# Node tables in the first pass of a graph sort: comparisons one unit ahead, two wide products, four stores

**Profile.** How to read it: one execution, slowest core, us unless ns; L and a number is a source line. 1 busy time by engine, 2 the same in 40 slices (tenths; PEclk the granted TensorE clock), 3 DMA queues, 4 the chain that set the end, 5 groups by cost and what they waited for, 6 DMA issues and landing times.

```text
span 3517.4 us, 83900 instructions
## 1 busy us (share of the span) xinstructions
PE 3007.9 (86%) x17711; PEld 2364.6 (67%) x17711; DVE 3046.3 (87%) x6235; ACT 2877.3 (82%) x10551; POOL 2367.9 (67%) x2443
## 2 busy tenths in 40 slices
PE   7777777677774678999999999999999999999976
PEld 6566653333334677878778777777777777777764
DVE  6766679999983447999999999999999999999978
ACT  2455559999994667999999999999999999999975
POOL 1233336777775777777777777777777777777760
PEclk9999998988887999999999999999999999999998
DMA  3011111111117666666666666666666666666681
GB/s 147 19 39 39 39 37 46 51 51 50 51 51 196 181 180 177 174 178 171 171 174 172 171 172 171 171 171 171 171 173 170 172 173 174 171 173 173 170 136 21
DMA packets 272698, 465.95 MB, mean 132 GB/s; under 512 B 156777, under 2 KB 181821, under 8 KB 272317
## 3 DMA queue, kind: packets, MB, share of 16 engines
q0 software_dynamic: 122496, 419.30, 44.0%
q1 hardware_dynamic: 149949, 44.44, 5.4%
HBM read 414.61 MB, written 48.97 MB: 132 GB/s over the span
## 4 chain that ended last, share of the span: by engine, by line
DVE 25%; PE 25%; issue 22%; DVEq 9%; ACT 6%; POOL 6%; DMA 4%; ACTq 1%; SPq 1%; POOLq 0%
DVEq L1245 7%; PE psum L1592 5%; DVE space L1310 5%; POOL space L657 4%; PE psum L1593 4%; DVE space L1323 3%; PE psum L1595 3%; DVE space L1249 3%; PE psum L1629 2%; ACT xall L747 2%; DVE space L1255 2%; DVE space L1318 2%; DVE space L1266 2%; POOL edge_table L638 2%; DMA space<-node_table,space 2%
## 5 line engine op out<-in xcount | busy, mean ns | idle before, releaser
L657 POOL DMA_INDIRECT space<-node_table,space x1712 | 1816.5, 1061 | 562.9 <-issue 466.6
L1592 PE MATMUL psum<-space 128*128 128x192 f32 x3424 | 907.7, 347 | 209.8 <-DVE space L1266 209.7
L915 ACT ACTIVATE space<-psum,space 128x64 f32<-128x64 f32 x3136 | 712.4, 406 | 155.0 <-PE psum L1629 115.5
L1593 PE MATMUL psum<-space 128*128 128x160 f32 x3424 | 751.3, 301 | 0.0
L1592 PEld LDWEIGHTS psum<-space 128*128 128x128 f32 x3424 | 529.1, 193 | 299.4 <-DVE space L1249 210.3
L815 ACT ACTIVATE space<-space 128x160 f32<-128x160 f32 x1712 | 605.4, 459 | 141.7 <-DMA space<-node_table,space 117.1
L1595 PE MATMUL psum<-space 128*128 128x96 f32 x3424 | 616.7, 262 | 0.0
L1593 PEld LDWEIGHTS psum<-space 128*128 128x128 f32 x3424 | 610.1, 192 | 0.0
L1595 PEld LDWEIGHTS psum<-space 128*128 128x128 f32 x3424 | 563.9, 192 | 0.0
L829 ACT ACTIVATE space<-iota,space 128x128 f32<-128x128 f32 x1712 | 554.9, 423 | 0.0
L638 POOL DMA_INDIRECT edge_table<-xall x404 | 393.8, 975 | 139.4 <-issue 95.0
(11 more groups left out here) (250 smaller groups left out, 4826.4 us busy)
## 6 DMA issues: line engine op xcount, KB each, us to landing
space<-node_table,space POOLq DMA_INDIRECT x1712
node_table<-space SPq DMA_DIRECT2D x48, 224.0 KB
edge_table<-space SPq DMA_DIRECT2D x8, 888.0 KB, 18.8
space<-edge_table SPq DMA_DIRECT2D x428, 16.0 KB
edge_table<-xall POOLq DMA_INDIRECT x404, 2.2
space<-in_x_dram SPq DMA_DIRECT2D x49, 80.0 KB, 1.8
xall<-in_x_dram SPq DMA_DIRECT2D x1, 3840.0 KB
out_dram<-space SPq DMA_DIRECT2D x49, 66.2 KB
```

Source lines behind the costliest of these rows:

```text
L657: g.indirect_dma_start(out=feat[r][:, j, :], out_offset=None, in_=nodes, in_offset=bass.IndirectOffsetOnAxis(ap=col_of[r][:, j:j + 1].bitc ...
L915: last = a.activation(prod_ss[h][:, :, n2 * (BANK // S) + k], psum[:, n % SRING, k * S:(k + 1) * S], ACT.Copy, scale=agg0[p][:, at:at + 1])
L1592: t.matmul(to, hot[r][:, j, :], feat[r][:, j, 0:SUMS], start=(n == 0), stop=False, skip_group_check=True)
L1593: t.matmul(to[:, 0:D], hot[r][:, j, :], feat[r][:, j, DIST_AT:DIST_AT + D], start=False, stop=False, skip_group_check=True)
```

**Timings so far.**

| what | before |
|---|---|
| median of 3 executions | 3525.77 us |
| the profiled execution's own time | 3519.18 us |
| its span in the profile | 3517.4 us |
| busy share of the span: TensorE, VectorE, ScalarE, GpSimd | 86%, 87%, 82%, 67% |
| granted TensorE clock, mean | 0.964 of full |
| first copy of node products on ScalarE starts | 141.0 us |
| last copy of node products on ScalarE starts | 517.8 us |
| ScalarE idle ahead of these 49 copies, released by the last product | 128.0 us, 48 times |
| the same, released by a store to the node table | 2.4 us, once |
| piece of the chain of waits that the first store to the node table takes | 6.12 us, from 141.57 |

**Task.**

```python
row, col = (edge_index[0], edge_index[1])
r_vec, dist = edge_attr_tensor[:, :3], edge_attr_tensor[:, 3:4]
xj = node_features[col]
s, v = xj[:, :64], xj[:, 64:].reshape(e, 32, 3)
m0 = s @ Wm_ss * dist * INV8 + jnp.einsum('eui,ei->eu', v, r_vec) @ Wm_vv * (INV_SQRT3 * INV_SQRT32)
m1 = (s @ Wm_sv)[:, :, None] * r_vec[:, None, :] * INV8 + jnp.einsum('eui,uw->ewi', v, Wm_vs) * dist[:, :, None] * INV_SQRT32
m0 = m0 + s @ Lm_s * INV8
m1 = m1 + jnp.einsum('eui,uw->ewi', v, Lm_v) * INV_SQRT32
agg = jax.ops.segment_sum(jnp.concatenate([m0, m1.reshape(e, 96)], axis=-1), row, num_segments=n)
...
x = _layernorm(x + node_features + upd, axis=-1)
```

**Patch.** ScalarE makes the four comparisons of unit u+1 at the start of unit u, ahead of that unit's copies for the nodes (unit 0's stand ahead of the loop); before, it made those of unit u itself, two ahead of the copy of the products and two behind it. The five node products per block (64, 64, 32, 192 and 96 columns, each to its place in the row) become two (160 and 288 columns), whose columns therefore stand in another order in PSUM and `node_row`. The store puts them in place by four transfers, with pieces of 256, 128, 768 and 384 bytes, where one transfer wrote rows of 1792 bytes.

```diff
--- before.py
+++ after.py
@@ -99,6 +99,7 @@
 
     table = nc.dram_tensor("edge_table", (ALL_RUNS, W), F32, kind="Internal").ap()
     nodes = nc.dram_tensor("node_table", (N, NODE), F32, kind="Internal").ap()
+    nodes_s = bass.AP(tensor=nodes.tensor, offset=0, ap=[[NODE, N], [DIST_AT, 2], [1, S]])
     batch_records = table[0:RUNS, :].rearrange("r f -> (r f)").rearrange("(q h p f) -> q p h f", h=2, p=P, f=HALF * REC)
 
     ctx = ExitStack()
@@ -486,7 +487,11 @@
 
             def store_nodes(n, at, rows):
                 sp.wait_ge(s_nc, n + 1)
-                sp.dma_start(nodes[at, :], node_row[rows, :]).then_inc(s_node, 16)
+                sp.dma_start(nodes_s[at, :, :],
+                             node_row[rows, 0:2 * S].rearrange("p (h c) -> p h c", h=2)).then_inc(s_node, 16)
+                sp.dma_start(nodes[at, T_AT:NODE], node_row[rows, 2 * S:D]).then_inc(s_node, 16)
+                sp.dma_start(nodes[at, S:S + 6 * V], node_row[rows, D:D + 6 * V]).then_inc(s_node, 16)
+                sp.dma_start(nodes[at, DIST_AT + S:T_AT], node_row[rows, D + 6 * V:NODE]).then_inc(s_node, 16)
 
             load_nodes(ds(N - P, P))
             sp.wait_ge(s_nt, 1)
@@ -645,7 +650,7 @@
             assert CHUNKS // SLOTS4 % 2 == 1
             write_runs(CHUNKS // SLOTS4 - 1, 0)
 
-            pool.wait_ge(s_node, 16 * NB)
+            pool.wait_ge(s_node, 64 * NB)
 
             def gather(q, r, first=False):
                 pool.wait_ge(s_merged, q + 1)
@@ -713,28 +718,35 @@
                 act.wait_ge(s_nm, n + 1)
                 if not first:
 
-                    act.wait_ge(s_node, n * 16)
+                    act.wait_ge(s_node, n * 64)
                 a.activation(node_row, psum[:, 3, 0:NODE], ACT.Copy).then_inc(s_nc, 1)
 
-            def unit(u, r, n, first=False, parts=2):
+            def compare_unit(u, r, first=False):
                 for h in range(SLOTS4):
-                    compare_runs(u * SLOTS4 + h, r % 2 * 4 + h, first and r < 2)
-                    if r % 2 == 0 and h == 1 and n is not None and not (first and r == 0):
+                    compare_runs(u * SLOTS4 + h, r % 2 * 4 + h, first)
+
+            def unit(u, r, n, first=False, parts=2, last=False):
+
+                if not last:
+                    compare_unit(u + 1, r + 1, first and r == 0)
+                if r % 2 == 0 and n is not None:
+                    if not (first and r == 0):
                         copy_rows(n - 1, first and r == 2)
-                if r % 2 == 0 and n is not None and not (isinstance(n, int) and n >= NB):
-                    copy_nodes(n, first and r == 0)
+                    if not (isinstance(n, int) and n >= NB):
+                        copy_nodes(n, first and r == 0)
                 if parts > 0:
                     second_parts(u - 1)
                 if parts > 1:
                     third_parts(u - 5)
 
+            compare_unit(0, 0, first=True)
             for u in range(8):
                 unit(u, u % 4, u // 2, first=(u < 4), parts=0 if u < 1 else 1 if u < 5 else 2)
             with act.Fori(2, NB // 2) as i:
                 for r in range(4):
                     unit(i * 4 + r, r, i * 2 + r // 2)
             for u in range(NB // 2 * 4, UNITS):
-                unit(u, u % 4, u // 2 if u // 2 <= NB else None)
+                unit(u, u % 4, u // 2 if u // 2 <= NB else None, last=(u == UNITS - 1))
             second_parts(UNITS - 1)
             for d in range(UNITS - 5, UNITS):
                 third_parts(d)
@@ -1220,7 +1232,7 @@
             four_chunks(CHUNKS // SLOTS4 - 1, 0, last=True)
             dve.wait_ge(s_sorted, CHUNKS)
 
-            dve.wait_ge(s_node, 16 * NB)
+            dve.wait_ge(s_node, 64 * NB)
             v.memset(sums[:, :, :], 0.0).then_inc(s_sums0, 1)
             dve.wait_ge(s_sums0, 1)
             v.engine_nop().then_inc(s_added, 2 * RING)
@@ -1526,13 +1538,8 @@
 
                     pe.wait_ge(s_nc, n)
                 s_, v_ = node_s[0:S, :], node_v[0:3 * V, :]
-                to = psum[:, 3, :]
-                t.matmul(to[:, 0:S], s_, wn_s[0:S, 0:S], start=True, stop=True, skip_group_check=True)
-                t.matmul(to[:, DIST_AT:DIST_AT + S], s_, wn_s[0:S, S:2 * S], start=True, stop=True, skip_group_check=True)
-                t.matmul(to[:, T_AT:NODE], s_, wn_s[0:S, 2 * S:D], start=True, stop=True, skip_group_check=True)
-                t.matmul(to[:, S:S + 6 * V], v_, wn_v[0:3 * V, 0:6 * V], start=True, stop=True, skip_group_check=True)
-                t.matmul(to[:, DIST_AT + S:T_AT], v_, wn_v[0:3 * V, 6 * V:9 * V], start=True, stop=True,
-                         skip_group_check=True).then_inc(s_nm, 1)
+                t.matmul(psum[:, 3, 0:D], s_, wn_s[0:S, :], start=True, stop=True, skip_group_check=True)
+                t.matmul(psum[:, 3, D:NODE], v_, wn_v[0:3 * V, :], start=True, stop=True, skip_group_check=True).then_inc(s_nm, 1)
 
             def unit(u, r, n, first=False, last=False):
                 if not last:
```

**Effect.** New time over old: 0.9663, so faster.

The median after the change is 3409.45 us (3407.12 to 3410.26), with 3526.87 us for the kernel before in the same comparison: ratio 0.9663, 95% interval 0.965 to 0.9676, so 117.4 us less. The forecast was 3421 us, with a range of 3402 to 3462 us.

A forecast was written before the change was run, and what follows sets the result against it. The prediction took a ring between TensorE and ScalarE to bound the first pass. Removed waits and shorter products, with an allowance for gaps, gave 5.75 us per block, 2.2 us x 48 = 105 us less: 3421 us, range 3402 to 3462.

The forecast's parts named there:

- the ring: First pass: ScalarE waits for the last product, TensorE's index matmuls for its comparisons; 76.2 us of waits to go.
- gaps: First pass: two nearly full engines in one ring will not both run without gaps, so 5.75 us per block, not 5.5.
- TensorE's floor: First pass: TensorE's least time per block after the change, 6.2 - 0.8 = 5.4 us, beside VectorE's 5.3.
- The products' term: Node products on TensorE: three of five pairs go, 1.19 us, 0.42 us comes back, 0.77 us saved per block.
- sum of 2.4 us per block: First pass: removed waits for comparisons and shorter products together, which would give 5.5 us per block.
- The 1.6 us: TensorE's index matmuls: waits for comparisons removed, 76.2 us over 47 blocks, 1.6 us per block.
- The strongest rival: Node store: four transfers take 8.6 us, blocks wait for row buffer, 0.66 us x 48 more, 3558 us; slower 0.03.

**Why the prediction was right, and where its terms were wrong.**

**The main cause.** The gain comes from the new order on ScalarE, and from it alone. With the comparisons one unit ahead and the five node products and the single store left as they were, the kernel took 0.9654 of the time before (0.9638 to 0.967); the whole change takes 0.9663 (3409.45 against 3526.87 us). Before, TensorE's small index matmuls idled 76.2 us in the first pass, 60.2 us of it for comparisons that ScalarE could not make while it waited for node products; after, they idle 10.6 us, and 6.3 us with the new order alone. A block of nodes went from 7.85 to 5.33 us, and to 5.28 us with the new order alone.

**What bounds the pass now.** The forecast read a ring between TensorE and ScalarE before, with VectorE starving behind it. That was right: one more 128x784 operation of VectorE per unit left the kernel before at 0.9997 of its time. After the change the same 101 operations cost 90 us, and VectorE is busy for 116.00 of 116 us (264 to 380 us). The pass went from the ring to VectorE's own stream: 6 operations per block (mark, pick and reduce, for two units) at 0.88 us from start to start are 5.28 us, against the 5.33 measured.

**The step that was mis-sized: gaps.** The forecast gave 5.75 us per block, because it put TensorE's floor at 5.4 us and VectorE's at 5.3 and held that two nearly full engines would not both run without gaps. VectorE did run without gaps. At 5.33 us the saving is 2.52 us x 48 = 121 us, where the forecast had 2.2 us x 48 = 105; the traces show the pass ending 120.2 us sooner, and the medians differ by 117.4.

**Why that floor was wrong.** It was read from TensorE's busy time, 78% of 7.94 us = 6.2 us, less 0.8 for the products. But a record of a matmul is no least time: four index matmuls in a row fill 0.29 us of record, where one that stands alone takes 0.18. With the new order and all five products the same work was recorded as 244.60 us in place of 301.27, and the block took 5.28 us ((394.0 - 140.5) / 48, from the first and last copy of products), well under the 6.2 us that TensorE was busy before. A part of that drop comes from nine short spells in which the matmuls ran faster; but one block outside them, all five products in it, took 5.01 us on TensorE. It had more room than its busy share said, so it didn't stand beside VectorE as a second bound.

**The products' term was counted at the wrong place.** The forecast added 0.77 us per block for the shorter products. Alone, under the old order, they and their stores gave 30 us (0.9915), 0.62 us per block: near enough. On top of the new order they gave nothing, since VectorE sets the time there either way. So the forecast's sum of 2.4 us per block came near the measured 2.5 with a false split, which is luck: the order gives it all (7.85 - 5.28 = 2.57 us), where 1.6 us had been put down to it. The 1.6 us counted only the recorded idle time; the index matmuls' busy time fell too, from 63.5 us (378 of them) to 36.2 (380) with the new order alone, as they now run close behind each other.

**The strongest rival.** Four stores of small pieces might have held each block. They didn't: with one store of whole rows (columns left out of place) the kernel took 0.9657 of the time before, with four 0.9663. SyncE's stream in the kernel after shows why there was room (timeline: start us, length us, engine, line, operation):

```profile
300.58 0.38 SPq L490 DMA_DIRECT2D node_table<-space  x1
...
301.15 0.34 SPq L492 DMA_DIRECT2D node_table<-space  x1
...
301.68 0.33 SPq L493 DMA_DIRECT2D node_table<-space  x1
...
302.19 0.33 SPq L494 DMA_DIRECT2D node_table<-space  x1
...
305.26 0.54 ACT L722 ACTIVATE space<-psum 128x448 f32<-128x448 f32 x1 [0.66 <-PE psum L1542]
```

All four are issued 1.94 us after the first begins, and the next copy into the row buffer starts 2.74 us later, held by the product and not by a store (the trace doesn't show when the four landed). In the whole pass one copy waited for a store, the second one, for 2.5 us; it did so before (2.4 us) as well.

**What to carry to other kernels.**

Where two engines serve each other in program order, look in each stream for work that stands behind a wait which it doesn't need, and move it ahead as far as its buffers allow: here eight buffers were enough for one unit, and the move cost no instruction. Ask then which engine is next: a stage speeds up until another stream is full, and savings that are not in that stream (here the wide products) are lost. A cheap test of who bounds a stage is one more harmless operation on the engine in question; it cost 0 us before the change and 90 us after. Start-to-start times in a stretch that runs tight are a better floor than busy shares where instructions overlap. And before a low recorded clock is blamed, the same matmuls are to be timed at either level: here 0.86 us stood at both.

**What was not expected of the hardware.**

**The clock.** With the change the record of TensorE's granted clock fell in the first pass. Its mean was 1.00 of full in the pass before (TensorE busy 78%), with the wide products alone (76%) and with one more mark per unit after the change (75%); it was 0.54 with the whole change from 136 to 400 us (busy 89%) and 0.57 with the order alone (busy 93%). 1.00 is the level of 2.4 GHz and 0.50 that of 1.2; it fell within the first blocks. Stretches of the kernel after (from:to and length in us; PE, PEld, DVE, ACT and POOL busy, with instructions; granted clock, DMA share, GB/s):

```profile
136.00:146.00 10.00, 8.21 (x48) 5.43 (x46) 10.00 (x12) 6.52 (x24) 5.55 (x12) 0.98 0.14 35
146.00:156.00 10.00, 8.51 (x41) 6.13 (x42) 10.00 (x12) 7.64 (x29) 4.68 (x11) 0.50 0.25 65
156.00:166.00 10.00, 9.08 (x48) 6.34 (x47) 10.00 (x12) 8.04 (x30) 7.00 (x14) 0.50 0.24 62
181.00:182.00 1.00, 1.00 (x8) 0.52 (x7) 1.00 (x2) 1.00 (x5) 0.95 (x4) 1.00 0.28 61
```

No matmul became longer by it: the 96x288 ones take 747 ns in the mean at 0.54 and 767 ns at 1.00, the 64x160 ones 523 and 537 ns, the 128x196 ones of the ranking 358 and 366 ns. The recorded level doesn't tell how fast they ran. Here are the four matmuls of a ranking, in the kernel before at a recorded 1.00, then in the kernel after at a recorded 0.50 and, in the last row, at a recorded 1.00:

```profile
181.14 0.86 PE L1499 MATMUL psum<-space 128*128 128x196 bf16 x4
...
155.78 0.86 PE L1511 MATMUL psum<-space 128*128 128x196 bf16 x4
...
181.41 0.52 PE L1511 MATMUL psum<-space 128*128 128x196 bf16 x4
```

Such a group took 0.51 or 0.52 us four times in the pass of the kernel after and nine times with the order alone, each time at a recorded 1.00; all others took 0.81 to 0.86 us. In the kernel before all of them did, under a recorded 1.00. So by the matmul times TensorE kept the slower pace nearly throughout the pass, before and after, and the fall of the record took nothing from it. The low record also comes without the change: of the 20 executions of the kernel before that were timed beside the experiments, four have a mean of 0.907 to 0.911 over the whole span where the others have 0.962 to 0.973, and they took 3518.1 to 3520.1 us, no more than the others.

The Trainium skill, page "TensorE: Matmul & The Clock Gate", section "What's actually happening", says that the engine's default is the throttled state and activity releases it. By its recorded level this case's trace shows the opposite pairing, the lower clock where the engine was busiest; by the matmul times it agrees, in that the fast spells stand only in kernels where TensorE was busier than before. The same page, section "Seeing it yourself", warns that such clock events in a trace have been seen to be unreliable; the 0.86 us at a recorded 1.00 and again at a recorded 0.50 agree with that.

**Marks beside GpSimd.** With the order alone the last position reduce starts at 399.7 us, with the whole change at 402.2. The marks take 961 ns in the mean in the one and 987 in the other, and 93 of them x 0.026 us are 2.4 us. Two marks in the kernel after, each with the GpSimd operation that runs at its start (timeline):

```profile
302.02 0.96 DVE L1134 TENSOR_TENSOR space<-space 128x784 bf16<-128x784 bf16 x1
302.10 1.06 POOL L608 TENSOR_TENSOR space<-space  x1 [1.59 <-ACT space L702]
...
304.64 0.31 POOL L603 TENSOR_TENSOR space<-space  x1
304.66 1.13 DVE L1134 TENSOR_TENSOR space<-space 128x784 bf16<-128x784 bf16 x1
```

Most marks take 0.96 us. The one that began 0.02 us behind a GpSimd operation took 1.13; where the mark began first, it kept its 0.96 and GpSimd's operation took 1.06 us, against 0.33 for the next one of its line. The Trainium skill, page "GPSIMD Engine Reference", section "1. Specifications", says that GpSimd shares its SBUF interfaces with VectorE, and that VectorE's instructions with two SBUF inputs contend with it; the mark has two, and these rows agree. That the wide products shift GpSimd's work onto the marks was not tested, and the timed ratios of the two kernels don't differ beyond their intervals.
